# One queue in a fixed order for all transfers of a row-scaling kernel

## The diff under test

ScalarE issues no transfers any more. SP issues all of them, on one queue and in a fixed order: alphas and bias, the first five loads, and then in turn the store of block b, once it is scaled, and the load of block b + 4, once block b - 1 is stored, into the slot that this block had. The final wait for all stores moves from ScalarE to SP.

```diff
             def load(b, s):
                 sp.dma_start(x[s][:], x_blocks[b]).then_inc(x_loaded[s], 16)
 
+            def store(b, s):
+                sp.dma_start(out_blocks[b], x[s][:]).then_inc(x_stored[s], 16)
+
+            sp.dma_start(staged[:, :, 0, :], alphas_dram).then_inc(alphas_staged, 16)
+            sp.dma_start(staged[:, :, 1, :], bias_dram).then_inc(bias_staged, 16)
             for s in range(STAGE):
                 load(s, s)
             sp.wait_ge(alphas_spread, 1)
             sp.wait_ge(bias_spread, 1)
             load(STAGE, STAGE)
+
+            for s in range(SLOTS):
+                sp.wait_ge(scaled, (s + 1) * R)
+                store(s, s)
+                if s > 0:
+                    sp.wait_ge(x_stored[s - 1], 16)
+                    load(SLOTS + s - 1, s - 1)
             with sp.Fori(1, ROUNDS) as r:
                 for s in range(SLOTS):
-                    sp.wait_ge(x_stored[s], r * 16)
-                    load(r * SLOTS + s, s)
+                    sp.wait_ge(scaled, r * (SLOTS * R) + (s + 1) * R)
+                    store(r * SLOTS + s, s)
+                    if s == 0:
+                        sp.wait_ge(x_stored[SLOTS - 1], r * 16)
+                        load(r * SLOTS + SLOTS - 1, SLOTS - 1)
+                    elif s <= TAIL:
+                        sp.wait_ge(x_stored[s - 1], r * 16 + 16)
+                        load(r * SLOTS + SLOTS + s - 1, s - 1)
             for s in range(TAIL):
-                sp.wait_ge(x_stored[s], ROUNDS * 16)
-                load(ROUNDS * SLOTS + s, s)
+                sp.wait_ge(scaled, (ROUNDS * SLOTS + s + 1) * R)
+                store(ROUNDS * SLOTS + s, s)
+            for s in range(SLOTS):
+                sp.wait_ge(x_stored[s], (ROUNDS + (1 if s < TAIL else 0)) * 16)
...
-            def store(b, s):
-                act.dma_start(out_blocks[b], x[s][:]).then_inc(x_stored[s], 16)
-
-            act.dma_start(staged[:, :, 0, :], alphas_dram).then_inc(alphas_staged, 16)
-            act.dma_start(staged[:, :, 1, :], bias_dram).then_inc(bias_staged, 16)
-
-            def rows(b, first, s):
+            def rows(first, s):
                 for j in range(R):
                     act.wait_ge(dot_done, first + j + 1)
                     add_one(s * R + j)
-                act.wait_ge(scaled, first + R)
-                store(b, s)
...
-            for s in range(SLOTS):
-                act.wait_ge(x_stored[s], (ROUNDS + (1 if s < TAIL else 0)) * 16)
```

6 lines of the change are left out of this document (3 added, 3 removed).

## The program it belongs to

```python
def reference(X, alphas, bias):      # X (16384, 4096), alphas (4096,), bias (4096,), all float32
    xa = X @ alphas
    val = X * xa[:, None]
    return val + bias + X
```

## The kernel as it stood

| what | before |
|---|---|
| median of 3 runs | 1247.5 us (1247.17 to 1247.94) |
| the profiled execution's own time | 1247.54 us |
| its span | 1245.7 us |
| VectorE (DVE) busy | 1135.5 us, 91% of the span, 384 instructions |
| ScalarE (ACT) busy | 27.2 us, 2% |
| q1 (loads of x) | 268.44 MB, 50.0% of the engines' span |
| q10 (stores, alphas, bias) | 268.47 MB, 49.9% |
| all transfers | 536.93 MB, mean 431 GB/s |
| one load of 4 MB, from issue to landing | 28.1 us (median) |
| one store of 4 MB, from issue to landing | 50.2 us (median) |

### Its profile

How to read it: one execution, slowest core, us unless ns; L and a number is a source line. 1 busy time by engine, 2 the same in 40 slices (tenths; PEclk the granted TensorE clock), 3 DMA queues, 4 the chain that set the end, 5 groups by cost and what they waited for, 6 DMA issues and landing times.

```text
span 1245.7 us, 1278 instructions
## 1 busy us (share of the span) xinstructions
DVE 1135.5 (91%) x384; ACT 27.2 (2%) x129; POOL 8.6 (1%) x6
## 2 busy tenths in 40 slices
DVE  5999999999898898988989889898898988989984
ACT  0000000000000000000000000000000000000000
POOL 2000000000000000000000000000000000000000
DMA  9999999999999999999999999999999999999998
GB/s 403 421 437 427 435 434 437 426 436 436 435 428 435 436 431 432 434 437 429 434 434 437 426 437 435 437 426 436 436 432 430 435 436 429 435 432 438 430 435 388
DMA packets 18498, 536.93 MB, mean 431 GB/s; under 512 B 2080, under 2 KB 2112, under 8 KB 2112
## 3 DMA queue, kind: packets, MB, share of 16 engines
q1 hardware_dynamic: 9216, 268.44, 50.0%
q10 hardware_dynamic: 9280, 268.47, 49.9%
HBM read 268.47 MB, written 268.44 MB: 431 GB/s over the span
## 4 chain that ended last, share of the span: by engine, by line
another core or an unknown queue 51%; DMA 20%; DVE 15%; issue 11%; SPq 1%; DVEq 0%; ACTq 0%
DMA out_y<-x 12%; DVE products L90 9%; DMA x<-in_r_X 8%; DVE x L97 6%; SPq L60 1%; DVEq L27 0%; SPq L67 0%; DVEq L88 0%; DVEq L116 0%; ACTq L130 0%
## 5 line engine op out<-in xcount | busy, mean ns | idle before, releaser
L90 DVE SCALAR_TENSOR_TENSOR products<-x,alphas_all 128x4096 f32<-128x4096 f32 x128 | 570.1, 4454 | 93.5 <-DMA x<-in_r_X 91.3
L97 DVE SCALAR_TENSOR_TENSOR x<-x,gain,bias_all 128x4096 f32<-128x4096 f32 x128 | 568.1, 4480 | 0.0
L127 ACT ACTIVATE gain<-dot 128x1 f32<-128x1 f32 x128 | 26.0, 203 | 1191.3 <-DVE products L90 1191.3
L90 DVE DVE_READ_ACCUMULATOR products<-x,alphas_all 128x1 f32 x128 | 18.1, 141 | 0.0
L78 POOL PARTITION_BROADCAST alphas_all<-x x1 | 4.3, 4294 | 7.9 <-DMA x<-in_L_rec_alphas 7.9
L81 POOL PARTITION_BROADCAST bias_all<-x x1 | 4.3, 4297 | 0.0
L127 ACT ACT_TABLE_LOAD x1 | 1.3, 1283 | 2.0 <-issue 2.0
L159 POOL MEMSET const-bfloat16-1.0<- 128x1 bf16 x1 | 0.1, 101 | 0.0
L159 POOL MEMSET const-uint8-127<- 128x1 uint8 x1 | 0.1, 101 | 0.0
L159 POOL MEMSET const-float32-0.0<- 128x1 f32 x1 | 0.1, 98 | 0.2 <-issue 0.2
L159 POOL MEMSET const-float32-1.0<- 128x1 f32 x1 | 0.1, 98 | 0.0
## 6 DMA issues: line engine op xcount, KB each, us to landing
x<-in_r_X SPq DMA_DIRECT2D x64, 4096.0 KB, 28.1
out_y<-x ACTq DMA_DIRECT2D x64, 4096.0 KB, 50.2
x<-in_L_rec_alphas ACTq DMA_DIRECT2D x1, 16.0 KB, 7.5
x<-in_L_rec_bias ACTq DMA_DIRECT2D x1, 16.0 KB, 9.9
```

The costliest lines, as they stand in the source:

```text
L90: nc.vector.scalar_tensor_tensor(products[:], x[s][:, j * D:(j + 1) * D], 1.0, alphas_all[:], ALU.mult, ALU.mult, accum_out=dot[:, k:k + 1 ...
L97: nc.vector.scalar_tensor_tensor(row, row, gain[:, k:k + 1], bias_all[:], ALU.mult, ALU.add).then_inc(scaled, 1)
L127: nc.scalar.activation(gain[:, k:k + 1], dot[:, k:k + 1], ACT.Copy, bias=1.0).then_inc(gain_ready, 1)
```

## Expected

The transfers, not VectorE, were taken to bound the kernel: 537 MB at 433 GB/s, 1240 us of the 1245.7 us span. The kernel's 1247.5 us plus 1.2 us for the later first load gave 1248.7 us, range 1244.5 to 1254 us.

## On the chip

The kernel needs nearly the same time, 0.40% more.

The changed kernel takes 1252.68 us (median of 6 runs, 1252.12 to 1253.76) against 1247.61 us for the kernel before on the same chip: a ratio of 1.0040, 95% interval 1.0027 to 1.0053. It is slower by 5.1 us. The profiled execution spans 1250.8 us instead of 1245.7, so the same 5.1 us are in the trace.

A forecast was written before the change was run, and what follows sets the result against it.

The forecast's parts named there:

- upper end: Top of the predicted range, 1254 us: each of 127 boundaries between transfers costs some 0.05 us, 6 us in all.
- the likeliest case: Whole kernel: 1248.7 us, no measurable change; chance 0.56 of staying within 0.2%.
- Slower by more than 0.2%: Whole kernel: the outcome on the slow side, chance 0.28, against 0.16 for faster.
- The transfers bound the kernel: Whole run: 537 MB at 433 GB/s take 1240 us of the 1245.7 us span; VectorE is not the bound.
- The queue never ran dry: Block loop: next load and store are queued or about to be when a store ends, about 19 us of work.
- the start: Kernel start: SP issues alphas and bias first, 0.62 + 0.60 us, so the first load starts about 1.2 us later.
- neither mixing nor separating directions should change the rate: Transfers on one queue: loads only ran at 431 GB/s, stores only at 435, so the rate should stay.
- The strongest way to slower: Boundaries between transfers: 127, no longer hidden by a second queue, some 0.05 us each, 6 us in all, 1254 us.

## Afterwards

### Why the prediction held in its range and missed in its cause

The prediction was 1248.7 us, no measurable change, with a range of 1244.5 to 1254. The time was 1252.68 us: in the range, near its upper end, and 4 us above the likeliest case. Slower by more than 0.2% had been given a chance of 0.28, and the kernel became 0.4% slower. That the range held is partly luck, as its upper end came from a cost that is not the one that was paid.

What held. The transfers bound the kernel: the DMA engines moved 432 to 434 GB/s in the middle before and after, so that neither one queue nor the order changed the rate there. The queue never ran dry, though a store is issued only when its block is scaled: before the last microseconds the mean share of the DMA engines at work was 1.00. And the start costs about what was forecast (1.2 us): SP issues the first load of x at 2.02 us instead of 0.73. With all stores but the last four turned into loads of the same size, one queue took 1251.08 us and two took 1249.92, 1.16 us apart.

In the Trainium skill, the page "DMA: Bandwidth & Descriptors", section "Issuing engines are not separate DMA queues", says that transfers issued from different engines run on the same 16 DMA engines and interleave, and that issuing from several saves only issue time. The 433 GB/s before and the 432 and 434 after agree on the rate; on the time they don't go far enough, for the end came 3.0 us later by what the packets of this trace show.

The step that failed put the cost of changes of direction on the one queue at nothing: "neither mixing nor separating directions should change the rate", taken to mean no change in time. It was read from a stretch with loads only (431 GB/s) and one with stores only (435 GB/s). The kernel before has no stretch in which one queue turns from loads to stores again and again, and the changed kernel is made of such turns. And a rate is a mean of 16 engines, while the end is set by the last one.

The main cause of the measured 5.1 us is a drift of the DMA engines. In the changed kernel all engines turn from a load to a store at about the same time, once per block. At that turn some engines' last packets of the load take up to 2.05 us instead of 1.213, and these engines fall further behind. After the first 60 us there are 91 packets over 1.24 us, against 3 in the kernel before, at least 80 of them just before such a turn; what they took beyond 1.213 us adds up to 23 us, and the lags of the five late engines at the end add up to 26 us. By 381 us the last engine is 6.2 us behind the first and stays there. At the end eleven engines are done by some 1244.2 us and five work on, the last to 1250.0 us. The drift costs 3.9 of the 5.1 us, 0.9 in the mean over the run and 3.0 at the end; the start costs 1.3.

That one queue alone does not make the drift was tested. With the stores made loads, in the same order and on the same one queue, the engines stayed within 1.6 us and only the start's microsecond was left. Stores alone are not to blame either: the kernel before writes the same bytes on its second queue, and its engines end within 2.1 us. In these traces several engines fell behind together only where loads and stores took turns on one queue; that the turn is what costs is read from the place of the slow packets.

The strongest way to slower was named as 0.05 us at each of 127 boundaries between transfers, 1254 us; the 0.05 us came from no row. It came near in size and is not what happened. From 600 to 1100 us there are as many boundaries per microsecond as in the rest of the run, and the rate is 434 GB/s. With each transfer cut into its two rows, twice as many boundaries, one queue was 4.0 us slower than two with the same cut (1256.99 against 1253.01 us); the cost did not double.

The start's 1.3 us are seen in the traces but did not come back alone. With the small loads returned to ScalarE the kernel took 1253.25 us, no less than the changed kernel; in its trace the engines drifted 8.4 us apart.

What stays open: which part of the path makes a late engine's last load packets slow, why five engines and not others fall behind, and why the drift stops where it does. The drift stopped at 3.5 us with stretches of one direction of 4.85 us (each transfer cut into its two rows, the direction changed after each). With stretches of 9.7 us it stopped at 4.9 us (the same cut, both rows in succession), 6.2 (the changed kernel) and 8.4 (the small loads on ScalarE), and with 19.4 us (two stores, then two loads) at 11. That suggests that the stretch bounds it; the times don't prove it, as the first differed from the second by only 0.8 us, and the order with the longest stretch ended in a wait for VectorE. Two queues are not free of late engines either: with the cut into rows, one engine ended 4.0 us behind in the slowest of ten runs, and 7 of 50 further runs of the kernel before took 1253 to 1264 us, of which no trace is kept.

### What to carry to other kernels

Where a kernel is bound by transfers, one queue in a fixed order need not take the time of two that mix, even at an equal rate: look at when each DMA engine ends, or at the share of engines at work in the last microseconds, and not at GB/s alone. When a stretch of a trace is used to price a new order, ask whether it holds the transition that the new order repeats. And before transfers are issued in another order, see what the last block waits for: two stores and then two loads in turn left the queue nearly idle for some 7 us at the end.

### What the runs showed of the hardware that was not expected

Transfers of 64 partitions, all on one queue, ran at 210 GB/s in the first 100 us, half the rate of transfers of 128 partitions, with packets of 2.56 us instead of 1.213. In the Trainium skill, the page "SBUF — State Buffer", section "Door 1: The DMA port swizzle (why `[64,N]` ≈ `[32,N]`)", says that partitions 0 to 63 reach 8 of SBUF's 16 ports, about 218 GB/s by its table; the 210 GB/s agree. But with both halves of a transfer in succession the rate rose by itself to 433 GB/s and held it from 600 to 1100 us, after the engines had drifted apart (by then up to 13 us between the first and the last engine's end of one transfer). That this drift is what raised the rate was not tested. With half a store and half a load in turn the rate was 291 GB/s from 600 to 1100 us, in the trace of a run of 1859 us.

Transfers of one direction were not the faster ones: loads in place of the stores made the kernel on two queues 2.1 us slower (1249.92 against 1247.86 us). Packets of 16 KB took 0.611 us, two of them 0.009 us more than one of 32 KB; as each packet starts some 0.004 us before the one ahead of it ends, that is 0.005 us net, or 5 us over the 1024 pairs of an engine. The kernel before took 1253.01 us with them against 1248.03.
